# Walking the field-pair blocks one at a time, with the dense layers on 32-column tiles and a gathered chunk moved ahead of a one-hot chunk

**Profile.** The page is one execution under the profiler, slowest core; times in us unless marked ns, Lnnn a source line. Parts: engine busy times, 40 slices in busy tenths (PEclk is TensorE's granted clock), DMA queues, the critical chain, the costliest instruction groups (busy, mean ns, idle before and its releaser), DMA issues.

```text
span 673.4 us, 12064 instructions
## 1 busy us (share of the span) xinstructions
PE 644.1 (96%) x5260; PEld 200.2 (30%) x5260; DVE 544.2 (81%) x537; ACT 72.8 (11%) x114; POOL 454.1 (67%) x472
## 2 busy tenths in 40 slices
PE   8878989999999999999999999999999999999998
PEld 5322322222222233222323333322223333223233
DVE  4969979888888999789977979887885677777771
ACT  5210101000011010110011101101011101001002
POOL 7777777777777777777777777777777777730000
PEclk9989979999999999999999999999999999999999
DMA  5671202210001021100110000000000010000000
GB/s 141 170 243 42 44 13 45 44 15 14 15 14 17 14 44 26 32 14 15 22 36 16 15 15 13 14 14 14 15 14 16 14 15 14 13 10 0 1 1 0
DMA packets 18692, 20.74 MB, mean 31 GB/s; under 512 B 8303, under 2 KB 16175, under 8 KB 18384
## 3 DMA queue, kind: packets, MB, share of 16 engines
q0 software_dynamic: 14848, 7.63, 8.2%
q1 hardware_dynamic: 3646, 12.07, 5.6%
q10 hardware_dynamic: 146, 0.27, 0.1%
HBM read 19.89 MB, written 0.05 MB: 30 GB/s over the span
## 4 chain that ended last, share of the span: by engine, by line
PE 71%; DVE 7%; POOL 2%; issue 1%; DMA 0%; ACT 0%; DVEq 0%
PE u_ps L845 23%; PE z_ps L857 20%; PE shared_ps L760 15%; DVE prod L721 6%; PE shared_ps L784 4%; PE shared_ps L817 3%; PE u_ps L839 3%; POOL rows L558 2%; PE shared_ps L794 2%; DVE onehot L687 1%; PE u_ps L899 1%; PE u_ps L760 1%; DMA rows<-tbl,ids_sb 0%; PE shared_ps L767 0%; ACT h_sb L654 0%
## 5 line engine op out<-in xcount | busy, mean ns | idle before, releaser
L721 DVE TENSOR_TENSOR prod<-u_ps,e_t 128x1024 f32<-128x1024 f32 x400 | 470.8, 1219 | 104.0 <-PE u_ps L845 69.3
L558 POOL DMA_INDIRECT rows<-tbl,ids_sb x464 | 453.3, 977 | 142.3 <-issue 140.5
L845 PE MATMUL u_ps<-e_t,w_sb 32*128 32x512 f32 x1440 | 205.6, 640 | 15.2 <-DVE prod L721 13.3
L857 PE MATMUL z_ps<-prod,ones 128*32 128x512 f32 x1600 | 199.3, 602 | 0.0
L760 PE MATMUL shared_ps<-z_t,w_sb 128*128 128x512 f32 x210 | 103.4, 617 | 0.0
L845 PEld LDWEIGHTS u_ps<-e_t,w_sb 32*128 32x128 f32 x1440 | 56.9, 183 | 138.8 <-DVE prod L721 87.9
L857 PEld LDWEIGHTS z_ps<-prod,ones 128*32 128x32 f32 x1600 | 39.5, 109 | 143.5 <-DVE prod L721 83.2
L784 PE MATMUL shared_ps<-onehot,tab 125*32 125x512 bf16 x1074 | 69.4, 390 | 3.9 <-DVE onehot L687 3.2
L687 DVE TENSOR_SCALAR onehot<-idh,row_no 125x2048 bf16<-125x2048 f16 (+2 forms) x118 | 70.7, 635 | 0.0
L760 PEld LDWEIGHTS shared_ps<-z_t,w_sb 128*128 128x128 f32 x210 | 35.9, 189 | 64.8 <-issue 53.5
L784 PEld LDWEIGHTS shared_ps<-onehot,tab 125*32 125x32 bf16 x1074 | 28.0, 98 | 51.0 <-issue 18.1
(11 more groups left out here) (41 smaller groups left out, 79.7 us busy)
## 6 DMA issues: line engine op xcount, KB each, us to landing
rows<-tbl,ids_sb POOLq DMA_INDIRECT x464
idh<-ids_half SPq DMA_DIRECT2D x9, 500.0 KB
w_sb<-w SPq DMA_DIRECT2D x1, 1792.0 KB
w_sb<-w_int SPq DMA_DIRECT2D x1, 1152.0 KB, 10.5
w_sb<-w_int SPq DMA_DIRECT2D x1, 896.0 KB
w_sb<-w_int SPq DMA_DIRECT2D x1, 640.0 KB, 8.1
z_t<-hot_tables SPq DMA_DIRECT2D x1, 531.2 KB
w_sb<-w SPq DMA_DIRECT2D x1, 512.0 KB
```

The source lines that it names most:

```text
L558: pool.indirect_dma_start(out=rows[:, slot, t * FPC + f, :], out_offset=None, in_=tables[ORDER[FPC * c + f]], in_offset=bass.IndirectOffse ...
L721: dve.tensor_tensor(prod[:, n % PROD_SLOTS, 2 * half:2 * half + 2, :], u_ps[:, bank:bank + 2, :], e_i, ALU.mult).then_inc(s_prod, 1)
L845: mm = pe.matmul(u_ps[:, half_banks(n, r), :], w_sb[E * r:E * r + E, q * P:(q + 1) * P], e_t[E * r:E * r + E, e_slot(g, QUADS[q][0]), :], ...
L857: mm = pe.matmul(z_ps[E * unit:E * unit + E, :], ones[:, E - FPC - FPC * pos:2 * E - FPC - FPC * pos], prod[:, n % PROD_SLOTS, unit, :], s ...
```

**Old kernel.**

| what | value |
|---|---|
| time, median of 3 runs (lowest, highest) | 675.95 us (675.94, 676.33) |
| the profiled execution: time, span | 675.14 us, 673.4 us |
| granted TensorE clock, mean of the execution | 0.992 of full |
| busy: TensorE, VectorE, GpSimd, ScalarE | 644.1, 544.2, 454.1, 72.8 us |
| VectorE product of one half quad (L721), mean, x400 | 1219 ns |
| 31 to 60 us: TensorE, VectorE busy | 24.11, 23.30 us |
| 60 to 167 us: TensorE, VectorE busy | 98.02, 95.11 us |
| 167 to 200 us: TensorE, VectorE busy | 32.03, 27.06 us |
| 200 to 333 us: TensorE, VectorE busy | 129.09, 120.46 us |
| GpSimd in the 40 slices of 16.8 us | 7 tenths in each of 35, then 3, then 0 |
| last turn on TensorE, turn(3, 9), starts | 611.0 us |

**Computes.**

```python
e = jnp.stack([tbl_f[ids[:, f]] for f in range(40)], axis=1)      # 2048 x 40 x 32, f32
z = jnp.einsum('bke,kef,bkf->bk', e[:, I], W, e[:, J])            # 780 pairs i < j, each with its own 32x32 W
h = jnp.concatenate([z, dense_ctx], axis=1)                       # 2048 x 796
h = jnp.maximum(h @ W_top1 + b_top1, 0.0)                         # 512
h = jnp.maximum(h @ W_top2 + b_top2, 0.0)                         # 256
y = h @ W_top3                                                    # 2048 x 1
```

**Patch.** Chunks change places in ORDER: the third one-hot chunk becomes chunk 3, and chunk 2 is gathered. HOT_IDS holds which chunks the one-hot ones are. The quads are no longer walked in pairs: every quad is multiply(n), add(n-1), side steps of n. Steps that were put on even quads are spread over both. Layer 1 and layer 2 use four matmuls on 32-column tiles in place of one on 128 columns. In group 0 the turns stand one quad later, the third one-hot chunk stands in quads 1 and 2, and layer 1 of group 0 has 16 early steps in place of 13. In group 1 turn(1, 8) goes from quad 27 to 29, turn(1, 9) from 35 to 37, the rest of layer 1 and layer 2 come earlier, and the one-hot chunk (2, 2) is spread over quads 40 to 49. The first ids are converted by VectorE and not by ScalarE, and the load of the later ids waits for the first table.

```diff
-ORDER = sorted(range(FIELDS), key=lambda f: TABLE_ROWS[f])
+HOT_IDS = [0, 1, 3]
+BY_SIZE = sorted(range(FIELDS), key=lambda f: TABLE_ROWS[f])
+ORDER = BY_SIZE[:2 * FPC] + BY_SIZE[3 * FPC:4 * FPC] + BY_SIZE[2 * FPC:3 * FPC] + BY_SIZE[4 * FPC:]
...
-GATHER_LIST = [(g, c) for g in range(GROUPS) for c in range(HOT[g], CHUNKS)]
-WARM_UP = [12, 10, 8]
+GATHER_LIST = [(g, c) for g in range(GROUPS) for c in range(CHUNKS) if c not in HOT_IDS[:HOT[g]]]
+WARM_UP = [6, 12, 8]
...
-EARLY_TILES = {0: [4, 5, 4, 0], LAST: [4, 5, 5, 6]}
+EARLY_TILES = {0: [3, 4, 4, 5], LAST: [4, 5, 5, 6]}
...
 def place_pairs(g, first, pairs, steps):
-    for n, step in enumerate(steps):
-        SIDE[g * N_QUADS + 2 * (first + n * pairs // len(steps))].append(step)
+    place(g, 2 * first, 2 * pairs, steps)
...
-place(0, 0, 1, hot_chunk(0, 2))
-for _c in range(3, CHUNKS):
-    place(0, FIRST_QUADS[_c] - TURN_LEAD, 1, turn(0, _c))
-place_pairs(0, 6, 2, hot_chunk(1, 0))
-place_pairs(0, 9, 2, hot_chunk(1, 1))
-place_pairs(0, 12, 3, hot_chunk(1, 2))
-place_pairs(0, 16, 3, early_steps(0, 0))
-place_pairs(0, 20, 3, early_steps(0, 1))
-place_pairs(0, 23, 2, early_steps(0, 2))
-
-place(1, 1, 1, turn(1, 3))
+place(0, 0, 1, turn(0, 2))
+place(0, 1, 1, hot_chunk(0, 2)[:4])
+place(0, 2, 1, hot_chunk(0, 2)[4:])
+place(0, 6, 1, turn(0, 4))
+place_pairs(0, 4, 2, hot_chunk(1, 0))
+place(0, 11, 1, turn(0, 5))
+place_pairs(0, 6, 3, hot_chunk(1, 1))
+place(0, 17, 1, turn(0, 6))
+place_pairs(0, 9, 3, hot_chunk(1, 2))
+place(0, 23, 1, turn(0, 7))
+place_pairs(0, 12, 2, early_steps(0, 0))
+place_pairs(0, 14, 2, early_steps(0, 1))
+place(0, 31, 1, turn(0, 8))
+place_pairs(0, 16, 3, early_steps(0, 2))
+place(0, 39, 1, turn(0, 9))
+place_pairs(0, 20, 5, early_steps(0, 3))
+
+place(1, 0, 1, turn(1, 2))
...
-place(1, 27, 1, turn(1, 8))
-place_pairs(1, 14, 4, layer1_steps(0, 3))
-place(1, 35, 1, turn(1, 9))
-place_pairs(1, 18, 2, layer2_steps(0, 0))
-place_pairs(1, 20, 2, layer2_steps(0, 1))
-place(1, 43, 1, [("layer3", 0)])
-place_pairs(1, 22, 3, hot_chunk(2, 2))
+place_pairs(1, 14, 1, layer1_steps(0, 3))
+place(1, 29, 1, turn(1, 8))
+place_pairs(1, 15, 2, layer2_steps(0, 0))
+place_pairs(1, 17, 2, layer2_steps(0, 1))
+place(1, 37, 1, turn(1, 9))
+place(1, 38, 1, [("layer3", 0)])
+place_pairs(1, 20, 5, hot_chunk(2, 2))
...
             sp.dma_start(ids_sb[:, 0:CHUNK_IDS], ids[:, 0:CHUNK_IDS]).then_inc(s_ids, 16)
             second_half_of_first_table()
+            sp.wait_ge(s_tab[0], 2 * 16)
             sp.dma_start(ids_sb[:, CHUNK_IDS:], ids[:, CHUNK_IDS:]).then_inc(s_ids_rest, 16)
...
             def layer1(ps, g, m, t, start, stop):
-                return pe.matmul(ps, w1_sb[:, t, m * P:(m + 1) * P], z_t[:, z_slot(g, t), :],
-                                 start=start, stop=stop)
+                for j in range(P // E):
+                    mm = pe.matmul(ps[E * j:E * j + E], w1_sb[:, t, m * P + E * j:m * P + E * j + E],
+                                   z_t[:, z_slot(g, t), :], start=start, stop=stop)
+                return mm
...
-                    mm = pe.matmul(shared_ps[:], w2_sb[:, k, m * P:(m + 1) * P], h1_sb[:, k, :],
-                                   start=(k == 0), stop=(k == N_M1 - 1))
+                    for j in range(P // E):
+                        mm = pe.matmul(shared_ps[E * j:E * j + E, :], w2_sb[:, k, m * P + E * j:m * P + E * j + E],
+                                       h1_sb[:, k, :], start=(k == 0), stop=(k == N_M1 - 1))
...
-            for n in range(0, ALL_QUADS, 2):
+            for n in range(ALL_QUADS):
                 multiply(n)
                 if n == FIRST_EARLY:
                     pe.wait_ge(s_mlp_w, 5 * 16)
-                if n >= 1 and sums_first(n):
+                if n >= 1:
                     add(n - 1)
                 for step in SIDE[n]:
-                    side(step)
-                multiply(n + 1)
-                if n >= 1 and not sums_first(n):
-                    add(n - 1)
-                add(n)
-                for step in SIDE[n + 1]:
                     side(step)
```

More of the change, by code:

```diff
@@ L30 @@
 HOT_CHUNKS = max(HOT)
-ORDER = sorted(range(FIELDS), key=lambda f: TABLE_ROWS[f])
+HOT_IDS = [0, 1, 3]
+BY_SIZE = sorted(range(FIELDS), key=lambda f: TABLE_ROWS[f])
+ORDER = BY_SIZE[:2 * FPC] + BY_SIZE[3 * FPC:4 * FPC] + BY_SIZE[2 * FPC:3 * FPC] + BY_SIZE[4 * FPC:]
+HOT_FIELDS = [f for k in range(HOT_CHUNKS) for f in ORDER[FPC * HOT_IDS[k]:FPC * HOT_IDS[k] + FPC]]
 HOT_P = 125
-SLICES = [TABLE_ROWS[f] // HOT_P for f in ORDER[:FPC * HOT_CHUNKS]]
-assert all(TABLE_ROWS[f] % HOT_P == 0 and TABLE_ROWS[f] <= 2048 for f in ORDER[:FPC * HOT_CHUNKS])
+SLICES = [TABLE_ROWS[f] // HOT_P for f in HOT_FIELDS]
+assert all(TABLE_ROWS[f] % HOT_P == 0 and TABLE_ROWS[f] <= 2048 for f in HOT_FIELDS)
 SLICE_KINDS = sorted(set(SLICES))
@@ L101 @@
 TURN_LEAD = 2
-HOT_LIST = [(g, c) for g in range(GROUPS) for c in range(HOT[g])]
-GATHER_LIST = [(g, c) for g in range(GROUPS) for c in range(HOT[g], CHUNKS)]
+HOT_LIST = [(g, k) for g in range(GROUPS) for k in range(HOT[g])]
+GATHER_LIST = [(g, c) for g in range(GROUPS) for c in range(CHUNKS) if c not in HOT_IDS[:HOT[g]]]
+GATHERED_FIELDS = [f for c in range(CHUNKS) if c not in HOT_IDS[:min(HOT)] for f in ORDER[FPC * c:FPC * c + FPC]]
 IDS_ROWS = 8 * len(HOT_LIST)
 IDS_COLS = FPC * B // 8
-WARM_UP = [12, 10, 8]
+WARM_UP = [6, 12, 8]
 FIRST_IDS = IDH_SLOTS * FPC
@@ L250 @@
 place_pairs(1, 11, 3, hot_chunk(2, 1))
-place(1, 27, 1, turn(1, 8))
-place_pairs(1, 14, 4, layer1_steps(0, 3))
-place(1, 35, 1, turn(1, 9))
-place_pairs(1, 18, 2, layer2_steps(0, 0))
-place_pairs(1, 20, 2, layer2_steps(0, 1))
-place(1, 43, 1, [("layer3", 0)])
-place_pairs(1, 22, 3, hot_chunk(2, 2))
+place_pairs(1, 14, 1, layer1_steps(0, 3))
[5 more added lines that the diff above has]
+place_pairs(1, 20, 5, hot_chunk(2, 2))
 for _g in range(2, GROUPS):
+    place(_g, 0, 1, turn(_g, 2))
     if HOT[_g] < 3:
-        place(_g, 0, 1, turn(_g, 2))
-    place(_g, 0 if HOT[_g] == 3 else 1, 1, turn(_g, 3))
+        place(_g, 1, 1, turn(_g, 3))
     place_pairs(_g, 1, 2, layer1_steps(_g - 1, 0))
@@ L298 @@
         place(_g, 35, 1, turn(_g, 9))
-def sums_first(n):
-    return (n - 1) % N_QUADS in TILE_ENDS or sum(step[0] != "turn" for step in SIDE[n]) < 2
 def quad_of(step):
@@ L320 @@
         _ahead = min(_ahead, BUILD_QUADS[_n + 1] - 1)
-    BUILD_QUADS[_n] = max(_ahead, HOT_QUADS[_n - OH_SLOTS] if _n >= OH_SLOTS else -1, -1)
+    BUILD_QUADS[_n] = max(_ahead, HOT_QUADS[_n - OH_SLOTS] if _n >= OH_SLOTS else -1, min(HOT_QUADS[_n], 0))
 FIRST_EARLY = quad_of(("early", 0, 0, 0))
@@ L347, in use_of @@
 def use_of(g, c):
-    return use("hot", HOT_LIST.index((g, c))) if c < HOT[g] else use("turn", GATHER_LIST.index((g, c)))
+    if c in HOT_IDS[:HOT[g]]:
+        return use("hot", HOT_LIST.index((g, HOT_IDS.index(c))))
+    return use("turn", GATHER_LIST.index((g, c)))
 def dlrm_kernel(nc, tables, hot_tables, ids, ids_hot, ids_first, ids_half, dense_t, w_int, w1, b1, w2, b2, w3, out):
@@ L571, in side @@
                 if step[0] == "hot" and is_last(step[1], step[2]):
-                    g, c = HOT_LIST[step[1]]
+                    g, k = HOT_LIST[step[1]]
                     act.wait_ge(s_filled, use(*step[:2]) + 1)
-                    act.copy(e_t[:, e_slot(g, c), :], shared_ps[:]).then_inc(s_drained, 1)
+                    act.copy(e_t[:, e_slot(g, HOT_IDS[k]), :], shared_ps[:]).then_inc(s_drained, 1)
                 if step[0] == "early" and step[1:3] != (LAST, 3) and step[3] == early_tiles(*step[1:3]) - 1:
@@ L617, in _ @@
             act.copy(warm[:], ones[:, 0:1])
-            act.wait_ge(s_first_ids, 16)
-            act.copy(first_ids_half, first_ids).then_inc(s_first_half, 1)
             for h in range(IDH_SLOTS):
@@ L632, in _ @@
                         first_parts(c)
-            for n in range(0, ALL_QUADS, 2):
+            for n in range(ALL_QUADS):
                 if n == N_QUADS:
                     act.wait_ge(s_mlp_w, 5 * 16)
-                if n >= 1 and sums_first(n):
+                if n >= 1:
                     z_out(n - 1)
                 for step in SIDE[n]:
-                    side(step)
-                if n >= 1 and not sums_first(n):
-                    z_out(n - 1)
-                z_out(n)
-                for step in SIDE[n + 1]:
                     side(step)
@@ L667, in _ @@
             dve.tensor_copy(eye_half[:], eye[0:FIRST_IDS, 0:FIRST_IDS]).then_inc(s_eye_half, 1)
+            dve.wait_ge(s_first_ids, 16)
+            dve.tensor_copy(first_ids_half, first_ids).then_inc(s_first_half, 1)
             dve.wait_ge(s_iota, len(SLICE_KINDS))
@@ L697, in last_parts @@
                                   ALU.subtract).then_inc(s_lo, 1)
-            for n in range(len(HOT_STEPS)):
+            for n in range(len(BEFORE)):
                 if n == 0:
@@ L704, in _ @@
                     last_parts(1)
[L705 to L709, removed]
+                build(n)
```

(10 more changed lines are left out.)

**Predicted.** TensorE was taken to bound the kernel from about 275 us, before that VectorE in group 0 and the gathers at 275.2 us; 675.95 - 10.5 (placement) - 0.5 (tail) + 1 (one-hot spreading) = 666 us, 661 to 673 us 8 times in 10.

**After the run.** The kernel now needs 1.4% more time.

The changed kernel takes 685.89 us (median of 4 runs, 685.07 to 686.89) against 676.14 us before: 1.0144 times as long, 95% interval 1.013 to 1.0159. The forecast was 666 us. The granted TensorE clock doesn't explain the difference: in the profiled executions it was 1.000 of full speed in the changed kernel and 0.992 in the kernel before.

What follows compares the result with a forecast made beforehand.

Steps and rivals of the forecast that it cites:

- The cost of a quad: Two quads with a layer step each, layers on the sums' tiling without a switch: 5.86 us against 5.90 us a pair.
- The gain by placement: Behind the 275 us landing, two quads and seven layer-1 steps fewer for TensorE: 10.5 us gained.
- the landing of the 13th gathered chunk: Gathered chunk for turn(1, 8), quad 27 of group 1: stays near 275 us, as the number of gathers doesn't change.
- this work would fit ahead of the landing: Between 31 and 200 us TensorE had 14.8 us idle against 10 us of added work.
- the pace behind the landing: Spreading group 1's last one-hot chunk, where VectorE has over 3 us a quad, costs about 1 us.
- The start: VectorE's 4.65 us idle, where quad 2 waited for the one-hot chunk, makes room for work moved ahead.
- the tail: The layer steps at the kernel's end give another 0.5 us.
- The way to slower: Switch still paid between sums and layer steps, 0.28 us a pair over some 60 pairs: 680 us; slower at all, chance 0.11.

**Why the prediction was wrong.**

**The main cause: a turn now stands directly behind the last step of the previous user of the one PSUM bank that they share.** The kernel was forecast to go from 675.95 to 666 us and took 685.89 us. Walking in pairs had kept turns and all other side steps in different quads, with a multiply and one or two sums between them. The change spreads the steps over both quads of a pair, so that 19 turns stand behind the last steps of another user in the same quad. Together with one more turn they had to wait until ScalarE or VectorE had emptied the bank: TensorE was idle for 17.2 us ahead of the turns, 0.8 to 0.9 us at most of them (0.59 or 0.70 us of ScalarE's read, and the hand-over on both sides). Before, it was idle for 4.6 us there, nearly all of it for gathers. With those last steps moved one quad ahead, and nothing else changed in what is computed (below, "the kernel with the gap"), the idle time ahead of the turns was 0.3 us and the kernel took 670.85 us: 15.0 us less than 685.89 us (14.4 us by the ratios to the kernel before), and faster than the kernel before (ratio 0.9931, interval 0.9908 to 0.9953). The forecast added up the durations of a quad's parts and looked for waits on gathers and on VectorE; it never asked who had to empty the bank between two side steps. That term was left out of the sum, and it turned the sign.

**The cost of a quad was forecast rightly.** The sum said that two layer steps in two quads would cost 5.86 us in place of 5.90 us, because layers on the tiling of the sums pay no switch. The trace has 1.07 + 1.00 + 0.86 us a quad, 5.86 us for two. With the layers put back to full width the step behind a sum was 1.06 us, and the kernel took 708.58 us, 22.7 us more; 111 quads with layer steps at 0.20 us make 22.2 us. That is what the Trainium skill states in "TensorEngine Tiling (Array Packing)", under "Key Properties": a change of tiling mode drains TensorE. The page gives no price; the traces here do: a sum costs 1.00 us behind a multiply and 0.85 us behind another sum (two of them take 1.85 us), a full-width layer step 1.06 us behind a sum and 0.86 us behind another such step, so 0.15 to 0.20 us a change. With column tiles alone in the old pairs, where a multiply stands on both sides of the layers anyway, the gain was about 1 us (ratio 0.9987, interval 0.9976 to 0.9998). In groups 2 and 3 that kernel was as quick as the kernel with the gap (304.0 and 304.3 us for the same 98 quads, 306.1 us before). So the walk quad by quad needs the tiles, but the tiles don't need the walk, and the walk by itself brought no pace.

**The gain by placement, forecast at 10.5 us, was mostly not there.** It was reckoned in TensorE's time: two quads and seven layer-1 steps fewer behind the landing of the 13th gathered chunk at 275 us, which was taken as a fixed point. Two steps of that failed.

The first is that this work would fit ahead of the landing. Before, TensorE waited only 1.30 us for it, so it had arrived at almost the same time itself, and work put ahead moves its own arrival. The forecast set 14.8 us of idle time between 31 and 200 us against 10 us of added work, but by the lists of steps only three of the seven layer steps, about 2.8 us, go into that stretch. The other four and the two quads, 7.7 us, go into the stretch behind it, where TensorE had been idle for 4.5 of 91.0 us (190.8 to 281.8 us). In the kernel with the gap, which has no wait for a gather left, quad 28 of group 1 starts at 274.5 us (before 275.9) and quad 30 at 281.0 us (before 281.8): the same quad is only 0.8 us early, where the forecast needed quad 30 at about the 275.9 us at which quad 28 had started.

The second is the pace behind the landing. Taking layer work away from quads 38 to 49 of group 1 saved little, as VectorE is busy there nearly all the time with the products and with a one-hot slice in each of ten quads. The kernel before did six layer-2 steps more there and took 37.1 us, with TensorE busy for 37.03 and VectorE for 34.60 us; the kernel with the gap takes 35.6 us, with TensorE busy for 32.70 and VectorE for 34.70 us. 4.3 us less work for TensorE bought 1.5 us. When VectorE built those slices for one field, or one run of fields, in place of four, its 2.3 us less gave 2.1 us in the same stretch of the changed kernel. The forecast had allowed 1 us for this.

**The start.** The forecast read 4.65 us of idle VectorE at the third quad as a gain. The gathered chunk did land in time, and quad 2 started 5.1 us earlier, but the one-hot chunk that it stepped ahead of had still to be made: at quad 3 the lead was 1.8 us. By quad 10 the changed kernel was 0.3 us behind, as VectorE had by then built more slices of the next group's one-hot chunk (7 from quad 4 on, where it had been 3). Between 31 and 60 us VectorE was busy for 27.99 of 29 us, where it had been 23.30 us.

Together: the kernel with the gap is 4.3 us faster than the one before. In the profiled executions it was 1.8 us ahead at the start of group 2, won another 1.8 us up to quad 48 of group 3, and 0.4 us in the tail (forecast 0.5). Of the 10 us that were expected, this is what there was; the waits for the bank then took 15 us. The runs also say roughly how the 4.3 us divide. With column tiles alone in the old pairs the kernel took 674.13 us, 1.0 us less than before, and its turns waited 7.4 us for gathers (before 4.4 us). The other 3.3 us, down to 670.85 us, came with the new order and placement, under which no turn waits for a gather. So the gathers did hold the old kernel back, as the forecast said, but by far less than 10 us. How much of this comes from the order of the chunks alone was not tried.

The way to slower that the prediction named, a switch paid between sums and layer steps (680 us), was not the one that came: the switch was not paid.

**What to carry to other kernels.**

When steps that share one PSUM bank are rearranged, write down for every neighbouring pair of users what TensorE does between them, and compare it with the time the reader needs to empty the bank; a step moved by one slot can cost more than the switches it saves. In a list of waits the sign of this is idle time ahead of a matmul that is ended by the engine that empties the bank and not by one that makes its operands. Order matmuls so that those of the same tiling stand side by side. Price moved work on the engine that sets the pace in the stretch it leaves and in the one it enters, and treat a landing as a fixed point only if the wait for it is as long as the gain that is claimed.

**What the runs showed of the hardware that was not expected.**

A float32 matmul of 128 rows and 512 moving columns cost TensorE 0.86 us both as one on 128 columns (2.77 less 1.91 us in the kernel before) and as four side by side on 32 columns. What made the difference was what stood before it: 0.86 us behind a sum on the same tiles, and 1.06 us at full width behind the same sum. From the end of the last matmul into a bank to the start of the next user it took 0.90 us with ScalarE's 0.70 us read of 128x512 between, so 0.2 us went to the two hand-overs.
